# A transformer block on one core: VectorE's work reordered, an earlier first score, and the output projection in three split terms

### What is the reference?

```python
# x: 8 x 256 x 256; 32 query heads, 8 key/value heads of 64; 64 experts, 6 chosen per token
mod = (silu(c) @ wmod).reshape(8, 6, 1, 256)
sa, ca, ga, sb, cb, gb = (mod[:, i] for i in range(6))   # ga, gb: size at least 0.25
h = layernorm(x) * (1 + ca) + sa
q, k = rope(h @ Wq + bq), rope(h @ Wk + bk)              # v = h @ Wv + bv
p = softmax([q @ k.T + window_mask, sink])               # window of 128 to each side
x = x + ga * ((p[..., :-1] @ v) @ Wo + bo)               # Wo: 2048 x 256, the output projection
h = layernorm(x) * (1 + cb) + sb
scores = sigmoid(h @ gate_w)                             # 4 of 8 groups, then 6 experts
y = routed(h, top6(scores + bias), capacity=48)          # per batch element the tokens go to buffers
shared = silu(h @ ws_gate) * (h @ ws_up) @ ws_down
x = x + gb * (y + shared)
```

### What does the change do?

VectorE: `inverse_sums` now comes ahead of `heads_out`; negated maxima and sink arguments are one operation for several heads; routing operations no longer stand between the rope products but after them; the shared expert's scaling comes ahead of most of the index work and writes `attn`; `route_match` is six small operations. The first norm's modulation is done by ScalarE with a scale and bias as it reads the transposed norm from PSUM, in place of two passes on GpSimd (VectorE for the first batch element). At the start Q0 and Q1 are projected into two score banks, and TensorE does 125 idle products. The output projection splits heads (ScalarE high, GpSimd low, every step) and weights (once, over the first eight steps). Buffers move: `rows` and `meta` no longer have memory of their own.

```diff
 # projections
+        def unit_bank(job):
+            return pj[:, :] if job.score_bank is None else sc[:, job.score_bank].rearrange("p i s -> p (i s)")
-                claim_unit(job)
+                if job is units["start", "V0"]:
+                    await_read(pe, units["start", "K0"])
+                elif job.score_bank is None:
+                    claim_unit(job)
 # GpSimd
-                if 0 <= b < B - 1 and l == 3:
-                    norm_modulate(b + 1)
+            def heads_low(n):
+                pool.wait_ge(heads_hi_done, n + 1)
+                split(nc.gpsimd, heads_hi[:], heads_lo[:], heads_t[:]).then_inc(heads_lo_done, 1)
...
                 if first:
                     rope_lo(first, 1 - par)
+                if exists(n - 2):
+                    heads_low(n - 2)
...
-                if ffn and l == 7:
-                    scatter(b - 1, pairs[6:9])
                 if now:
                     rope_add(now)
...
                 if 0 <= b < B - 1 and l == 7:
                     residual(pool, b)
+                if ffn and l == 7:
+                    scatter(b - 1, pairs[6:])
...
+                if 0 < n <= HKV:
+                    out_weights_low(n - 1)
 # ScalarE
             def ht_high(b):
                 await_unit(act, norm_unit(b))
-                nc.scalar.activation(ht_hi[:].rearrange("p k s -> p (k s)"), pj[:, :], ACT.Copy).then_inc(ht_hi_done, 1)
+                if b == 0:
+                    act.wait_ge(mod_step, MOD_FIRST)
+                for m in range(KM):
+                    nc.scalar.activation(ht_full[:, m], pj[:, m * S:(m + 1) * S], ACT.Identity, bias=mod_c[:, 0, b, m:m + 1],
+                                         scale=mod_c[:, 1, b, m:m + 1]).then_inc(pj_read, 2)
+                act.wait_ge(pj_read, 4 * norm_unit(b).pj + 4)
+                nc.scalar.activation(ht_hi[:], ht_full[:], ACT.Copy).then_inc(ht_hi_done, 1)
+            def heads_high(n):
+                act.wait_ge(heads_done, n + 1)
+                if n > 0:
+                    act.wait_ge(op_done, n)
+                nc.scalar.activation(heads_hi[:], heads_t[:], ACT.Copy).then_inc(heads_hi_done, 1)
...
+                if exists(n - 1):
+                    widen_inverse(n - 1, 1 - par)
+                if exists(n - 2):
+                    heads_high(n - 2)
...
-                    widen_inverse(n - 1, 1 - par)
-                if exists(n) and l != 0:
+                if exists(n):
                     exps(n, par, 0)
 # VectorE
-                for h in (2 * pair, 2 * pair + 1):
-                    nc.vector.tensor_scalar(neg_max[:, par, h], row_max[:, par, h], -1.0, k["neg_sink"][:, s, h:h + 1],
-                                            ALU.mult, ALU.min).then_inc(neg_max_done, 1)
+                nc.vector.scalar_tensor_tensor(neg_max[:, par, :, heads], row_max[:, par, :, heads], -1.0,
+                                               k["neg_sink"][:, s:s + 1, heads].to_broadcast((P, NT, 2)),
+                                               ALU.mult, ALU.min).then_inc(neg_max_done, 1)
...
+                if exists(n - 1):
+                    inverse_sums(n - 1, 1 - par)
                 if exists(n - 2):
                     heads_out(n - 2)
-                if exists(n - 1):
-                    inverse_sums(n - 1, 1 - par)
...
             def ffn_products(b, l, part):     # stands between the rope products
-                if l == 3:
-                    route_groups(fb, part)
-                if l == 4:
-                    route_experts(fb, part)
-                if l == 5: ...                # route_slots, route_index
-                if l == 6:
-                    route_weights(fb, part)
             def ffn_rest(b, l):               # after them
                 if l == 5:
-                    route_index(fb, 1)
-                    route_index(fb, 2)
+                    route_slots(fb, 0)
                     shared_out(fb)
+                    for part in range(1, 3):
+                        route_slots(fb, part)
+                    for part in range(3):
+                        route_index(fb, part)
 # TensorE
-                pe.wait_ge(heads_done, n + 1)
+                pe.wait_ge(heads_lo_done, n + 1)
...
-                        last = nc.tensor.matmul(op[:, i], heads_t[:, m, i * P:(i + 1) * P], k["wo"][:, s * 2 + m],
-                                                start=(s == 0 and i == 0 and m == 0),
-                                                stop=(s == HKV - 1 and m == 1), skip_group_check=True)
+                        terms = ((heads_hi, k["wo_hi"]), (heads_hi, k["wo_lo"]), (heads_lo, k["wo_hi"]))
+                        for j, (a, w) in enumerate(terms):
+                            last = nc.tensor.matmul(op[:, i], a[:, m, rows], w[:, s * 2 + m],
+                                                    start=(s == 0 and i == 0 and m == 0 and j == 0),
+                                                    stop=(s == HKV - 1 and m == 1 and j == 2), skip_group_check=True)
...
             def start():
+                pe.wait_ge(ones_set, 1)
+                first_idle_products(45)
                 pe.wait_ge(cond_step, 3)
                 pe.wait_ge(mod_in, 16)
-                for m in range(KM): ...       # spreads the modulation over 128 partitions in op
+                modulation(range(2)).then_inc(mod_first, 1)
+                first_idle_products(50)
                 pe.wait_ge(ident_in, 16)
                 turn_norm(0)
+                first_idle_products(30)
```

More of the change, by code:

```diff
@@ L94, in __init__ @@
         self.rope, self.par = rope, None if rope is None else rope % 2
+        self.score_bank = None
 def plan():
@@ L110, in plan @@
         place("start", name, name)
+    for bank, name in enumerate(("Q0", "Q1")):
+        table["start", name].score_bank = bank
     for n in range(NG_ALL + AHEAD):
@@ L162, in build @@
         early = dict(
-            rows=sb("rows", [HALF, ROWS, 2, M]), rows_in=[ctx.enter_context(nc.semaphore(f"rows_in{i}")) for i in range(ROWS)],
-            meta=sb("meta", [P, E // 2, ROW - M]), meta_in=ctx.enter_context(nc.semaphore("meta_in")))
+            rows_in=[ctx.enter_context(nc.semaphore(f"rows_in{i}")) for i in range(ROWS)],
+            meta_in=ctx.enter_context(nc.semaphore("meta_in")))
         with ExitStack() as c:
@@ L191, in build @@
             proj_end = nc.sbuf_base
+            wo_at = nc.sbuf_base
             k.update(wo=sa("wo", [P, H * D // P, M]))
+            k.update(
+                wo_lo=nc.alloc_sbuf_tensor_at("wo_lo", [P, H * D // P, M], F32R, offset=wo_at),
+                wo_hi=sa("wo_hi", [P, H * D // P, M], F32R))
             w = expert_weights(nc, ctx, base, proj_end)
@@ L227, in sem @@
             return c.enter_context(nc.semaphore(name))
-        mod_a, h_norm, ht_hi, ht_lo, rope_a, rope_b = (k[n] for n in ("mod_a", "h_norm", "ht_hi", "ht_lo", "rope_a", "rope_b"))
+        ht_full, h_norm, ht_hi, ht_lo, rope_a, rope_b = (
+            k[n] for n in ("ht_full", "h_norm", "ht_hi", "ht_lo", "rope_a", "rope_b"))
         q_t = sb("q_t", [P, 2, 2, 2, S], F32R)
@@ L238, in attention @@
         heads_t = sb("heads_t", [P, 2, S])
+        heads_hi = sb("heads_hi", [P, 2, S], F32R)
+        heads_lo = sb("heads_lo", [P, 2, S], F32R)
         attention_end = nc.sbuf_base
[L240 to L246, removed]
+        more_expert_weights(nc, w, attention_end - ROWS_BYTES)
+        early["rows"] = nc.alloc_sbuf_tensor_at("rows", [HALF, ROWS, 2, M], F32, offset=w["at"])
+        row_max = sb("row_max", [P, 2, NT, R])
+        neg_max = sb("neg_max", [P, 2, NT, R])
+        sink_arg = sb("sink_arg", [P, 2, NT, R])
+        sink_exp = sb("sink_exp", [P, 2, NT, R])
+        row_sum = sb("row_sum", [P, 2, NT, R])
+        inv_sum = sb("inv_sum", [P, 2, NT, R])
         gate_a = sb("gate_a", [P, 1, M])
@@ L274, in attention @@
         hs_t = sb("hs_t", [F, S])
-        shared = sb("shared", [P, NT, M])
         sbias = sb("sbias", [P, NT, E])
@@ L309, in attention @@
         w_in = [sem(f"w_in{u}") for u in range(NU)]
[L310 to L313, removed]
+        const_in, zeroed, ones_set, cond_exp, cond_step, const_step = (
+            sem(n) for n in ("const_in", "zeroed", "ones_set", "cond_exp", "cond_step", "const_step"))
+        mod_first, mod_done, mod_step, mod_turned, mod_out = (
+            sem(n) for n in ("mod_first", "mod_done", "mod_step", "mod_turned", "mod_out"))
         w_hi_done, w_lo_done, stat_step = (sem(n) for n in ("w_hi_done", "w_lo_done", "stat_step"))
-        mod_a_in, mod_b_in, gate_a_in = sem("mod_a_in"), sem("mod_b_in"), sem("gate_a_in")
-        preset, h_scaled, h_mult, h_ready, ht_hi_done, ht_ready = (
-            sem(n) for n in ("preset", "h_scaled", "h_mult", "h_ready", "ht_hi_done", "ht_ready"))
+        mod_b_in, gate_a_in = sem("mod_b_in"), sem("gate_a_in")
+        preset, h_scaled, ht_hi_done, ht_ready = (
```

(143 more changed lines are left out.)

101 lines of the change are left out of this document (41 added, 60 removed).

### What does the profiler show before the change?

How to read it: one execution, slowest core, us unless ns; L and a number is a source line. 1 busy time by engine, 2 the same in 40 slices (tenths; PEclk the granted TensorE clock), 3 DMA queues, 4 the chain that set the end, 5 groups by cost and what they waited for, 6 DMA issues and landing times. The chain is left out here.

```text
span 960.0 us, 22415 instructions
## 1 busy us (share of the span) xinstructions
PE 835.3 (87%) x8374; PEld 687.9 (72%) x8374; DVE 743.4 (77%) x2048; ACT 573.2 (60%) x1774; POOL 419.3 (44%) x371
## 2 busy tenths in 40 slices
PE   4798999998899989998999899989998988499475
PEld 2677788777777777777777777777777867367264
DVE  3488778788988898889888988898889866467255
ACT  2277667765776577657765776577657671035333
POOL 3353434436643664366436543654365323226400
PEclk9899999999999999999999999999999999889689
DMA  8452040205110302040000000000010099684376
GB/s 306 129 160 67 2 93 9 67 2 129 29 67 2 104 8 67 2 101 8 13 2 22 6 13 2 21 7 2 1 21 7 2 296 225 172 234 120 142 270 233
DMA packets 53306, 75.93 MB, mean 79 GB/s; under 512 B 10787, under 2 KB 45715, under 8 KB 53072
## 3 DMA queue, kind: packets, MB, share of 16 engines
q1 hardware_dynamic: 40304, 63.53, 21.5%
q10 hardware_dynamic: 7088, 6.88, 3.3%
q0 software_dynamic: 5808, 4.09, 1.5%
HBM read 52.33 MB, written 34.66 MB: 91 GB/s over the span
## 5 line engine op out<-in xcount | busy, mean ns | idle before, releaser
L613 ACT ACTIVATE probs_t<-tb 128x512 f32<-128x512 f32 x256 | 139.5, 601 | 188.4 <-PE tb L1346 188.2
L663 ACT ACTIVATE probs<-sc,neg_max 128x256 f32<-128x256 f32 x512 | 238.2, 506 | 16.1 <-DVE neg_max L810 15.6
L525 POOL TENSOR_TENSOR rope_a<-rope_a,rope_b 128x512 f32<-128x512 f32 x80 | 103.6, 1295 | 290.3 <-DVE rope_b L798 289.6
L804 DVE TENSOR_REDUCE row_max<-sc 128x4 f32<-128x1024 f32 x128 | 154.9, 1210 | 33.9 <-PE sc L1334 33.7
L1346 PE MATMUL tb<-ident,probs 128*128 128x128 f32 x1024 | 138.4, 277 | 14.4 <-issue 13.2
L1346 PEld LDWEIGHTS tb<-ident,probs 128*128 128x128 f32 x1024 | 112.5, 141 | 25.8 <-issue 17.3
L1360 PE MATMUL tb<-probs_t,v 128*64 128x256 f32 x1024 | 124.6, 385 | 0.0
L663 ACT ACTIVATION_READ_ACCUMULATOR probs<-sc,neg_max 128x1 f32 x512 | 122.2, 239 | 0.0
L1383 PE MATMUL op<-wo,heads_t 128*128 128x256 f32 x512 | 121.2, 380 | 0.8 <-DVE heads_t L833 0.8
L1334 PE MATMUL sc<-k_t,q_t 32*128 32x256 f32 x3072 | 110.6, 289 | 0.0
L1309 PE MATMUL pj<-ht_hi,w_hi 128*128 128x256 f32 x320 | 99.8, 312 | 9.2 <-DVE rope_b L798 7.4
(11 more groups left out here) (201 smaller groups left out, 1518.8 us busy)
## 6 DMA issues: line engine op xcount, KB each, us to landing
expert_rows_out<-zero SPq DMA_DIRECT2D x8, 1536.0 KB, 6.6
w_gate_up<-in_w_gate_up SPq DMA_DIRECT2D x16, 768.0 KB, 10.7
gathered<-expert_rows_out SPq DMA_DIRECT2D x8, 1536.0 KB, 8.0
w_down<-in_w_down SPq DMA_DIRECT2D x16, 384.0 KB, 13.0
expert_rows_in<-zero SPq DMA_DIRECT2D x1, 3264.0 KB, 12.9
mod_b<-modulation ACTq DMA_DIRECT2D x8, 384.0 KB
rows<-expert_rows_in SPq DMA_DIRECT2D x13, 192.0 KB, 7.7
w_raw<-in_wqkv SPq DMA_DIRECT2D x8, 256.0 KB, 8.2
```

What stands on the lines that cost most here:

```text
L525: nc.gpsimd.tensor_tensor(rope_a[:, job.par], rope_a[:, job.par], rope_b[:, job.par], ALU.add).then_inc(roped, 1)
L613: nc.scalar.activation(dst, tb[bank][:, :], ACT.Copy).then_inc(drained[bank], 1)
L663: nc.scalar.activation(probs[:, par, i, h], sc[:, h, i], ACT.Exp, bias=neg_max[:, par, h, i:i + 1], accum_out=row_sum[:, par, h, i:i + 1]) ...
L804: nc.vector.tensor_reduce(row_max[:, par, heads], sc[:, heads], AX.X, ALU.max).then_inc(row_max_done, 1)
```

### How long did it take before?

| | |
|---|---|
| time, median of 3 runs | 961.85 us (961.16 to 962.04) |
| the profiled execution | 962.0 us, span 960.0 us, granted clock 0.97 |
| TensorE, matmuls / weight loads | 835.3 us (87%) / 687.9 us (72%) |
| VectorE | 743.4 us (77%), 2048 instructions |
| ScalarE | 573.2 us (60%), 1774 instructions |
| GpSimd | 419.3 us (44%), 371 instructions |

### Did it help?

About level: a run takes 0.46% less time than it did.

| | before | after |
|---|---|---|
| time, median of 20 runs each | 960.89 us (957.54 to 968.94) | 956.85 us (953.07 to 964.05) |
| ratio, 95% interval | | 0.9954 [0.9934, 0.9974] |
| profiled execution: span, clock | 960.0 us, 0.970 | 952.7 us, 0.954 |

A forecast was written before the change was run, and what follows sets the result against it. TensorE's nearly unbroken stream from about 40 to 720 us was taken as the bound, after a start mostly spent waiting. Savings 10 + 22 + 11 = 43 us, less 1 us: 962 - 42 = 920 us, between 902 and 941 us.

The forecast's parts named there:

- The output projection in three fp32r terms: TensorE's output projection: 1.45 us of weight loads in place of 1.60 us, saving 0.15 us a step, about 10 us.
- The new ScalarE copy falls in its idle time: ScalarE's added copy for the output projection was to run while the scores run, with no cost counted.
- The new GpSimd split is not wanted until late in the step: GpSimd's added split for the output projection was taken to be needed only late in each step, with no cost counted.
- the 1 us set aside for collisions: Whole kernel: 1 us given back for new collisions, against 43 us of expected savings.
- VectorE's new order: TensorE's waits: most of 11.1 us (shared expert) and half of 12.0 us (rope products) go, with similar ones: 22 us.
- The start: Ahead of the steady steps: Q0, Q1 and V0 waits, modulating passes off VectorE, idle products raising the clock: 11 us together.
- The strongest way to a slower kernel is contention: 64 added GpSimd splits each hold VectorE some 1.1 us on the path: 70 us, about 990 us; chance of slower 0.06.

### Why the prediction missed

The main cause of the outcome is the low split of the heads on GpSimd (the operation that makes the low part of the heads for the three-term output projection), 1.29 us in each of 64 steps. Without it the changed kernel took 907.7 us (ratio to before 0.9410 [0.9349, 0.9471]), with it 956.9 us (0.9954 [0.9934, 0.9974]). Some 52 us of the gain went there, and 4.6 of the 5.4 per cent remain when TensorE neither waits for the split nor uses it (0.9871 [0.9810, 0.9932]). So it is the operation itself, in GpSimd's stream, that costs.

How it costs can be followed in one place. The steps of a batch element are named l = 0 to 7. When the router's scatters of l = 6 are out, GpSimd makes the low part of the queries, the low part of the heads and a rope addition back to back, from 410.98 to 414.75 us. VectorE's negation of the row maxima, which reads two operands from SBUF, falls into that and lasts 3.88 us in place of 0.16 us, and the exponentials wait. Without the low split GpSimd is earlier against the step, its scatters ending 1.3 us after the start of l = 7 and not 3.6 us, and no negation is held for more than 0.64 us from 200 to 700 us. The Trainium skill, page "SBUF — State Buffer", section "Who interferes with whom", says that a VectorE instruction with two SBUF inputs contends with a GpSimd instruction that reads SBUF and that the loser blocks fully; by that rule the negation is exposed and the maxima, which read PSUM, are not. The trace agrees: the changed kernel's negations last 0.16 to 3.90 us, its 128 maxima 1.21 to 1.23 us each, though beside 59 of them GpSimd computes for over 0.6 us.

From there the lateness goes down VectorE's work in order: the scaling of the attention output, the residual (on GpSimd), the second norm up to its shift, and behind the shift the product that writes `heads_t`. TensorE begins the second half of its transposes of l = 1 when `heads_t` is written. Microseconds after the start of step l = 7, in one steady element; the last column is the distance between the two weight loads around TensorE's stop:

| kernel | attention scaled | residual | norm's shift | `heads_t` written | TensorE goes on | its stop |
|---|---|---|---|---|---|---|
| before | 8.2 | 15.0 | 25.2 | 26.0 | 26.1 | 2.1 |
| changed, no low split | 7.1 | 9.5 | 23.9 | 25.0 | 25.1 | 2.6 |
| changed, plain float32 projection | 7.3 | 9.4 | 24.2 | 25.3 | 25.4 | 2.3 |
| changed, low split on VectorE | 7.5 | 9.9 | 25.0 | 26.0 | 26.1 | 2.8 |
| changed, three scatters moved | 10.5 | 13.1 | 27.5 | 28.7 | 28.7 | 0.7 |
| changed, old order of scatters | 10.5 | 17.4 | 29.1 | 30.2 | 30.2 | 1.7 |
| changed, split not waited for | 10.5 | 13.1 | 29.2 | 30.3 | 30.4 | 4.0 |
| changed | 10.5 | 13.1 | 27.7 | 31.8 | no stop here | |

In every kernel but the changed one TensorE goes on within 0.1 us of the writing of `heads_t`, some 1 us behind the start of the shift. So VectorE's queue, and not TensorE's own work, holds the steps l = 7, 0, 1 there: they take 34.7 to 36.8 us where GpSimd has no low split to make, 40.4 to 42.8 us where it has, in every order of the scatters. In the changed kernel TensorE stops earlier, in l = 0, 4.9 us for the split, with the clock at 0.57 in the 6.5 us behind it, and `heads_t` then waits for TensorE. That wait looks like the cause, and it is on the path there, but taking it away gives little: with three of six scatters moved behind the split, no wait for it was over 1.0 us and the kernel took 953.2 us (0.9927 [0.9898, 0.9956]). Nor does the granted clock set the time: it is 0.95 in the changed kernel and where the split is not waited for, and 0.97 in that run of 953.2 us as in the kernel before.

Point by point:

- The output projection in three fp32r terms in place of float32 was to save 0.15 us a step, about 10 us: right in size. With plain float32 the steps from the first scores to the last took 710.5 us, with three terms and no low split 700.4 us. A step that TensorE bounds went from 9.54 to 9.25 us, 0.3 us and not 0.15 us, but not every step is bound by TensorE. The two kernels' medians are 14 us apart (922.0 and 907.7 us).
- "The new ScalarE copy falls in its idle time": right for the kernel without the low split, which was the fastest of all; in the changed kernel the copy stands ahead of the second norm's scaling in l = 1 and makes it late, but TensorE does not feel it: the norm is ready at 443.8 us and TensorE turns it at 445.7 us.
- "The new GpSimd split is not wanted until late in the step": this is the step that failed, together with the 1 us set aside for collisions. It asked only when the result is wanted, and overlooked that the operation queues behind scatters, makes GpSimd's other work later and holds VectorE. Measured, the split cost 52 us by the ratios, 46 us by the profiled spans (906.5 and 952.7 us).
- VectorE's new order was to save 22 us: about right. The changed kernel with the plain projection took 922.0 us (0.9599 [0.9545, 0.9653]), 38 us less than before; 13.6 us of that is the earlier first score (25.9 in place of 39.5 us), which leaves about 25 us. No run takes the order alone back, so the 25 us hold all else that changed too, as the first norm's modulation on ScalarE.
- The start was to save 11 us: 12.7 us in the changed kernel. The modulating passes that leave VectorE gave none of it: the first projection starts at 16.70 us, as before at 16.76 us. What followed shortened: the four first projections took 5.7 us in place of 15.7 us, one straight behind the other, and for K0, Q0 and Q1 with loads 0.12 us apart in place of 0.21 us.
- "The strongest way to a slower kernel is contention": the right mechanism in kind, priced at 70 us against 42 us and given a chance of 0.06. The measured price is three quarters of that, but not as 1.1 us in each of 64 steps: against the kernel without the split six elements lose some 6.8 us each in l = 7, 0, 1, and l = 2 to 6 lose nothing. So the sum behind the 70 us was not how it came, and its nearness to the measured 52 us is in part luck. A mechanism that the trace already showed, 1.26 us for 16 elements, belonged in the sum, not in the tail.

What stays open: how the 44 us that the unused split costs divide between the held negation, the held steps of the norm (one of them lasts 2.98 us in l = 0) and the later place of GpSimd's other work. The table gives a reading of one element: against the kernel without the split TensorE goes on 5.3 us later, and 3.4 us of that are there at the scaling of the attention output, behind the held negation. No run separates them; the low split on VectorE takes all three away at once and adds 0.69 us of VectorE a step (942.9 us). Of the 46 us between the profiled spans of the changed kernel and of that without the split, 4.6 us lie behind the last scores, where the kernels are nearly alike; the tail took 179 to 188 us in the profiles and why is not known.

### What carries over to other kernels?

Price an operation put on GpSimd not by GpSimd's idle share but by what VectorE runs beside it: find the small VectorE operations that feed the critical chain, those with two SBUF inputs first, and count the GpSimd operations that may stand back to back in front of them. When the largest wait in a profile is removed and the next step grows by as much, look for the chain that spans both. A gain in TensorE's stream is worth taking only with its helpers placed: here the same three products gave 10 to 14 us without the low split and lost 34 us with it on GpSimd.

### What did the runs show of the hardware?

A held VectorE operation did not get in between two GpSimd operations that followed each other closely: it waited through three, 3.80 to 3.90 us in three kernels, ending with the third, and this although in the changed kernel its record begins 0.08 us ahead of the first of the three. An operation of VectorE on one SBUF input and constants was held as well, in l = 0 of the changed kernel:

```profile
428.86 2.98 DVE L978 TENSOR_SCALAR y<-z 128x2 int32<-128x2 int32 x1
```

It began while a scatter was under way (428.32 to 429.29 us) and ended as the low split, the second of two GpSimd operations in a row behind it, ended (431.81 us).

On TensorE a gap of 4.9 us was followed by 6.5 us at a granted clock of 0.57, so near the lower of its two levels of 1.2 and 2.4 GHz, in which the loads of the projection stood 0.21 us apart in place of 0.12 us. In the kernel after, which runs idle products from 1.0 us on, the loads of the first projections stood 0.12 us apart, in the kernel before 0.21 us; the granted clock of the profile reads 1.00 from 15 to 25 us in both, so there the distance of the loads shows what that column does not. No run takes the idle products alone away.
